# Criss-cross attention: own queries and keys projected from high and low fp32r parts, with two and one loaded lines in turn

## The diff under test

One loaded line fewer in every second group: even groups load two lines and turn two, odd groups load one and turn three. The buffers of turned lines become a ring of eight single lines. The own half of each tile is split into a high fp32r part (ScalarE, own_high) and a low one (GpSimd, own_low). They are kept in t_hi and t_lo, the buffers which the second stage uses for the transposed sums, one half of each for even and one for odd groups. The weights of queries and keys are split once at the start. The own projection takes three fp32r products for each of four blocks of channels, in place of one fp32 product. In ScalarE's pass g, own_high of group g + 4 stands after keep_turned of group g + 3; in GpSimd's pass g, own_low of group g + 2 stands ahead of keep_own of group g.

```diff
--- before.py
+++ after.py
@@ -37,8 +37,10 @@
 NC = WH // LINES
 TILE = LINES * C
 GP = LINES * P
-LOADED = 2
-TURNED = LINES - LOADED
+LOADED = (2, 1)
+LOADED_MOST = max(LOADED)
+TURNED_TWO = 2 * LINES - sum(LOADED)
+TURNED_ALL = H // LINES // 2 * TURNED_TWO
 PAIRS = LINES // 2
 OWN = LINES * WH
 HALF = WH // 2
...
@@ -46,7 +48,7 @@
 L_RING = 3
 C_RING = 3
 S_RING = 2
-T_RING = 3
+T_RING = 8
 O_RING = 4
 PAD = 1024
 AHEAD = 7
...
@@ -93,7 +95,19 @@
 
     def turned(self, r):
 
-        return self.n * TURNED + r - LOADED
+        first = self.n // 2 * TURNED_TWO + self.s * (LINES - LOADED[0])
+        return first + r - LOADED[self.s]
+
+    def turned_lines(self):
+
+        return range(LOADED[self.s], LINES)
+
+    def turn_free(self, r):
+
+        if self.turned(r) < T_RING:
+            return 0
+        return next(g.line(r2) + 1 for g in map(Group, range(self.n)) for r2 in g.turned_lines()
+                    if g.turned(r2) == self.turned(r) - T_RING)
 
     def all_line(self, r):
 
...
@@ -122,8 +136,8 @@
 
 
         tiles = sb("tiles", [P, X_RING, TILE])
-        x_lines_in = sb("x_lines_in", [P, L_RING, LOADED * C])
-        x_turned = sb("x_turned", [P, T_RING, TURNED * C])
+        x_lines_in = sb("x_lines_in", [P, L_RING, LOADED_MOST * C])
+        x_turned = sb("x_turned", [P, T_RING, C])
 
         x_hi = sb("x_hi", [P, LINES, C], F32R)
         x_lo = sb("x_lo", [P, LINES, C], F32R)
...
@@ -139,6 +153,8 @@
         xb = sb("xb", [P, LINES, C])
         ost = sb("ost", [P, 2, TILE])
         wqk = sb("wqk", [P, CK, P])
+        wqk_hi = sb("wqk_hi", [P, CK, P], F32R)
+        wqk_lo = sb("wqk_lo", [P, CK, P], F32R)
         wv_hi = sb("wv_hi", [P, CK, C], F32R)
         wv_lo = sb("wv_lo", [P, CK, C], F32R)
         gbv = sb("gbv", [P, C])
...
@@ -234,9 +253,20 @@
         def x_tile(g):
             return tiles[:, g.n % X_RING, :]
 
+        def own_part(buffer, g, ck=None):
+
+            v = buffer[:, :, :].rearrange("p r n -> p (r n)")[:, g.s * CK * OWN:(g.s + 1) * CK * OWN]
+            v = v.rearrange("p (m n) -> p m n", n=WH)
+            return v if ck is None else v[:, ck * LINES:(ck + 1) * LINES]
+
+        def own_tile(g, ck=None):
+
+            v = x_tile(g).rearrange("p (m n) -> p m n", n=P)[:, :, 0:WH]
+            return v if ck is None else v[:, ck * LINES:(ck + 1) * LINES]
+
         def x_row(g, r):
-            if r >= LOADED:
-                return x_turned[:, g.n % T_RING, (r - LOADED) * C:(r - LOADED + 1) * C]
+            if r >= LOADED[g.s]:
+                return x_turned[:, g.turned(r) % T_RING, :]
             return x_lines_in[:, g.n % L_RING, r * C:(r + 1) * C]
 
         def x_col_slot(c):
...
@@ -275,7 +305,10 @@
                 if g.n >= L_RING:
 
                     sp.wait_ge(z_mm, (g.n - L_RING + 1) * LINES)
-                sp.dma_start(x_lines_in[:, g.n % L_RING, :], x_lines[g.n]).then_inc(xt_in[g.n % L_RING], 16)
+                first = g.s * LOADED[0] * C
+                size = LOADED[g.s] * C
+                sp.dma_start(x_lines_in[:, g.n % L_RING, 0:size],
+                             x_lines[g.n // 2, :, first:first + size]).then_inc(xt_in[g.n % L_RING], 16)
 
             def load_cols(c):
                 if c.n < C_RING:
...
@@ -408,6 +441,12 @@
                         nc.gpsimd.tensor_copy(own[half_rows(odd), g.n * PAIRS + pair],
                                               new[half_rows(pair), odd]).then_inc(own_ok, 1)
 
+            def own_low(g, ck=None):
+
+                pool.wait_ge(own_hi_ok, ck + 1 if g.n == 0 else g.n + CK)
+                nc.gpsimd.tensor_tensor(own_part(t_lo, g, ck), own_tile(g, ck), f32(own_part(t_hi, g, ck)),
+                                        ALU.subtract).then_inc(own_lo_ok, 1)
+
             def xc_low(c, r):
 
                 pool.wait_ge(xch_ok, c.line(r + 1))
...
@@ -426,7 +465,14 @@
                 nc.gpsimd.tensor_tensor(wv_lo[:, ck, :], xb[:, ck, :], f32(wv_hi[:, ck, :]),
                                         ALU.subtract).then_inc(wv_split, 1)
 
+            for ck in range(CK):
+                own_low(row(0), ck)
+            own_low(row(1))
             for g in range(NR):
+                if row(g + 2):
+
+                    wait(pool, own_ok, g * 4)
+                    own_low(row(g + 2))
                 keep_own(row(g))
 
             pool.wait_ge(own_ok, NR * 4)
...
@@ -446,6 +492,16 @@
 
         @block.scalar
         def _(act):
+            def own_high(g, ck=None):
+                if g.n == 0:
+                    act.wait_ge(x_first[ck], 16)
+                else:
+
+                    act.wait_ge(x_in[g.n % X_RING], (g.loads(X_RING) - (g.n % X_RING == 0)) * 16)
+
+                wait(act, qk_mm, g.n - 1)
+                nc.scalar.activation(own_part(t_hi, g, ck), own_tile(g, ck), ACT.Copy).then_inc(own_hi_ok, 1)
+
             def keep_lower(g):
                 if g.n == 0:
 
...
@@ -488,7 +544,7 @@
             def keep_turned(g, r):
 
                 act.wait_ge(xt_mm, g.turned(r) + 1)
-                wait(act, z_mm, (g.n - T_RING + 1) * LINES)
+                wait(act, z_mm, g.turn_free(r))
                 nc.scalar.activation(x_row(g, r), ps_t[0][:, :], ACT.Copy).then_inc(turned_ok[0], 1)
 
             def xc_high(c, r):
...
@@ -504,6 +560,9 @@
             def zt_high(c, r):
 
                 act.wait_ge(zt_mm, c.line(r + 1))
+                if c.n == 0:
+
+                    act.wait_ge(qk_mm, NR)
                 wait(act, y_mm, c.line(r) - LINES + 1)
                 nc.scalar.activation(t_hi[:, r, :], ps_t[r % 2][:, :], ACT.Copy).then_inc(zth_ok, 1)
 
...
@@ -517,6 +576,12 @@
                 act.wait_ge(wv_in, 16)
                 nc.scalar.activation(wv_hi[:, ck, :], xb[:, ck, :], ACT.Copy).then_inc(wv_hi_ok, 1)
 
+            act.wait_ge(w_in, 16)
+            nc.scalar.activation(wqk_hi[:, :, :], wqk[:, :, :], ACT.Copy).then_inc(wsplit, 1)
+            for ck in range(CK):
+                own_high(row(0), ck)
+            own_high(row(1))
+            own_high(row(2))
             for g in range(-3, NR):
                 keep, weigh, turn = row(g + 2), group(g + 1), row(g + 3)
                 if keep:
...
@@ -527,9 +592,11 @@
                     row_factor(weigh)
                 if weigh:
                     pt_high(weigh)
-                for r in range(LOADED, LINES):
-                    if turn and turn.turned(r) % 2 == 0:
+                for r in turn.turned_lines() if turn else ():
+                    if turn.turned(r) % 2 == 0:
                         keep_turned(turn, r)
+                if g >= -1 and row(g + 4):
+                    own_high(row(g + 4))
                 if WV_SPLIT <= g < WV_SPLIT + 2:
                     wv_high(2 * (g - WV_SPLIT))
                     wv_high(2 * (g - WV_SPLIT) + 1)
...
@@ -555,6 +622,9 @@
 
         @block.vector
         def _(dve):
+            dve.wait_ge(wsplit, 1)
+            nc.vector.tensor_tensor(wqk_lo[:, :, :], wqk[:, :, :], f32(wqk_hi[:, :, :]), ALU.subtract).then_inc(wsplit, 1)
+
             def scale_bias():
 
                 dve.wait_ge(b_in, 2 * 16)
...
@@ -650,7 +720,7 @@
             def keep_turned(g, r):
 
                 dve.wait_ge(xt_mm, g.turned(r) + 1)
-                wait(dve, z_mm, (g.n - T_RING + 1) * LINES)
+                wait(dve, z_mm, g.turn_free(r))
                 nc.vector.tensor_copy(x_row(g, r), ps_t[1][:, :]).then_inc(turned_ok[1], 1)
 
             def zt_low(c, r):
...
@@ -713,8 +783,8 @@
                 if now:
                     keep_sums(now, 0)
                     keep_sums(now, 1)
-                for r in range(LOADED, LINES):
-                    if turn and turn.turned(r) % 2 == 1:
+                for r in turn.turned_lines() if turn else ():
+                    if turn.turned(r) % 2 == 1:
                         keep_turned(turn, r)
                 if g == WV_SPLIT:
                     scale_bias()
...
@@ -762,7 +832,7 @@
         def _(pe):
 
             pe.wait_ge(const_ok, 3)
-            pe.wait_ge(w_in, 16)
+            pe.wait_ge(wsplit, 2)
 
             def x_block(g, ck):
                 return x_tile(g)[:, ck * GP:(ck + 1) * GP].rearrange("p (r n) -> p r n", r=LINES)
...
@@ -786,8 +856,12 @@
 
             def project_own(g):
                 for ck in range(CK):
-                    last = nc.tensor.matmul(ps_y[g.s][:, 0:OWN].rearrange("p (r n) -> p r n", r=LINES), wqk[:, ck, :],
-                                     x_block(g, ck)[:, :, 0:WH], start=ck == 0, stop=ck == CK - 1)
+                    pe.wait_ge(own_lo_ok, ck + 1 if g.n == 0 else g.n + CK)
+                    bank = ps_y[g.s][:, 0:OWN].rearrange("p (r n) -> p r n", r=LINES)
+                    nc.tensor.matmul(bank, wqk_hi[:, ck, :], own_part(t_hi, g, ck), start=ck == 0, stop=False)
+                    nc.tensor.matmul(bank, wqk_lo[:, ck, :], own_part(t_hi, g, ck), start=False, stop=False)
```

(14 more changed lines are left out.)

## The program it belongs to

```python
B, C, H, W = (4, 512, 128, 128)
q = jnp.einsum('oc,bchw->bohw', Wq, x) + bq[None, :, None, None]
k = jnp.einsum('oc,bchw->bohw', Wk, x) + bk[None, :, None, None]
v = jnp.einsum('oc,bchw->bohw', Wv, x) + bv[None, :, None, None]
energy_H = jnp.einsum('bchw,bciw->bhwi', q, k)
energy_H = jnp.where(diag, -jnp.inf, energy_H)
energy_W = jnp.einsum('bchw,bchj->bhwj', q, k)
attn = jax.nn.softmax(jnp.concatenate([energy_H, energy_W], axis=-1), axis=-1)
attn_H, attn_W = (attn[..., :h], attn[..., h:])
out = jnp.einsum('bciw,bhwi->bchw', v, attn_H)
out = out + jnp.einsum('bchj,bhwj->bchw', v, attn_W)
return gamma[0] * out + x
```

## Where the time went without the edit

| | before |
|---|---|
| median of 3 runs | 520.16 us (518.97 to 520.88) |
| the profiled execution | 518.95 us, span 517.4 us |
| PE, PEld | 480.7 us (93%), 362.8 us (70%) |
| DVE, ACT, POOL | 306.1 us (59%), 190.3 us (37%), 219.7 us (42%) |
| memory read, written | 85.39 MB, 33.55 MB |

### One profiled run, no edit

The page is one execution under the profiler, slowest core; times in us unless marked ns, Lnnn a source line. Parts: engine busy times, 40 slices in busy tenths (PEclk is TensorE's granted clock), DMA queues, the critical chain, the costliest instruction groups (busy, mean ns, idle before and its releaser), DMA issues.

```text
span 517.4 us, 10608 instructions; the slowest of 8 cores (513.9 to 517.4 us)
## 1 busy us (share of the span) xinstructions
PE 480.7 (93%) x3010; PEld 362.8 (70%) x3010; DVE 306.1 (59%) x613; ACT 190.3 (37%) x549; POOL 219.7 (42%) x268
## 2 busy tenths in 40 slices
PE   2999998999899989865999999999999999999997
PEld 1767666666666656523888888887888888888885
DVE  0355544554434555246767686767676777677773
ACT  0544333433323333251542344334442444244410
POOL 1222212222222222172645665575547554656570
PEclk9999999999989999886999999999999999999999
DMA  7999999999999999976444575447544764467222
GB/s 192 311 332 319 319 325 315 321 324 319 313 326 319 311 312 262 319 259 166 162 148 174 168 245 177 155 159 244 191 148 151 244 225 141 155 214 241 86 82 82
DMA packets 26766, 119.71 MB, mean 231 GB/s; under 512 B 3262, under 2 KB 3262, under 8 KB 16606
## 3 DMA queue, kind: packets, MB, share of 16 engines
q1 hardware_dynamic: 26710, 119.03, 70.9%
HBM read 85.39 MB, written 33.55 MB: 230 GB/s over the span
## 4 chain that ended last, share of the span: by engine, by line
PE 69%; DMA 26%; DVE 1%; issue 1%; ACT 1%; SPq 0%; DVEq 0%; ACTq 0%
DMA x_lines_in<-x_lines 25%; PE ps_y L900 11%; PE ps_y L902 11%; PE ps_y L901 11%; PE ps_z L848 7%; PE ps_t L890 6%; PE ps_y L789 5%; PE ps_z L875 3%; PE ps_z L873 3%; PE ps_z L874 3%; PE ps_p L834 2%; PE ps_y L782 2%; PE ps_t L856 2%; PE ps_e L813 2%; DMA tiles<-x_rows 2%
## 5 line engine op out<-in xcount | busy, mean ns | idle before, releaser
L414 POOL TENSOR_TENSOR x_lo<-tiles,x_hi 128x512 fp32r<-128x512 f32 x64 | 82.5, 1291 | 109.6 <-ACT x_hi L501 109.6
L408 POOL COPY qk_own<-qk_row 64x128 f32<-64x128 f32 x128 | 51.4, 402 | 170.6 <-DVE qk_row L577 157.8
L900 PE MATMUL ps_y<-wv_hi,t_hi 128*128 128x512 f32 x256 | 105.9, 414 | 0.2 <-DVE t_lo L659 0.2
L902 PE MATMUL ps_y<-wv_hi,t_lo 128*128 128x512 f32 x256 | 100.5, 392 | 0.0
L901 PE MATMUL ps_y<-wv_lo,t_hi 128*128 128x512 f32 x256 | 99.8, 390 | 0.0
L508 ACT ACTIVATE t_hi<-ps_t 128x512 fp32r<-128x512 f32 x64 | 38.0, 594 | 148.9 <-PE ps_t L890 148.8
L654 DVE COPY x_turned<-ps_t 128x512 f32<-128x512 f32 x32 | 22.1, 691 | 109.9 <-PE ps_t L856 109.9
L420 POOL TENSOR_TENSOR xb<-tiles,gbv 128x512 f32<-128x512 f32 x64 | 82.5, 1291 | 1.2 <-DVE ost L689 1.2
L689 DVE SCALAR_TENSOR_TENSOR ost<-ps_y,scale,xb 128x512 f32<-128x512 f32 x64 | 47.9, 749 | 45.5 <-PE ps_y L902 44.4
L789 PE MATMUL ps_y<-tiles,wqk 128*128 128x256 f32 x256 | 65.4, 399 | 0.0
L659 DVE TENSOR_TENSOR t_lo<-ps_t,t_hi 128x512 fp32r<-128x512 f32 x64 | 44.1, 689 | 26.7 <-ACT t_hi L508 26.7
(11 more groups left out here) (65 smaller groups left out, 686.6 us busy)
## 6 DMA issues: line engine op xcount, KB each, us to landing
tiles<-x_rows SPq DMA_DIRECT2D x31, 1024.0 KB, 17.8
x_lines_in<-x_lines SPq DMA_DIRECT2D x32, 512.0 KB, 17.5
row_sums<-ost SPq DMA_DIRECT2D x64, 256.0 KB, 14.7
tiles<-x_cols SPq DMA_DIRECT2D x16, 1024.0 KB, 8.7
tiles<-row_sums SPq DMA_DIRECT2D x15, 1024.0 KB, 6.7
out<-ost SPq DMA_DIRECT2D x15, 1024.0 KB, 4.8
tiles<-x_rows SPq DMA_DIRECT2D x4, 256.0 KB, 7.9
xb<-w_v SPq DMA_DIRECT2D x1, 1024.0 KB, 20.1
```

The costliest lines, as they stand in the source:

```text
L408: nc.gpsimd.tensor_copy(own[half_rows(odd), g.n * PAIRS + pair], new[half_rows(pair), odd]).then_inc(own_ok, 1)
L414: nc.gpsimd.tensor_tensor(x_lo[:, r, :], x_col(c, r), f32(x_hi[:, r, :]), ALU.subtract).then_inc(xcl_ok, 1)
L900: nc.tensor.matmul(bank, t_hi[:, r, l], wv_hi[:, ck, :], start=ck == 0, stop=False)
L902: last = nc.tensor.matmul(bank, t_lo[:, r, l], wv_hi[:, ck, :], start=False, stop=ck == CK - 1)
```

## Timing with the edit

The edit cost 2.8% of the run time.

The changed kernel takes 534.38 us (median of 4 runs, 533.91 to 544.75) against 519.57 us (518.82 to 520.88) before: ratio 1.0283, 95% interval 1.0265 to 1.0301, slower. In some runs a part of the cores, mostly one die, was granted a lower clock (0.94 and less) and took longer; with own_high moved and with the uneven lines alone this was so in every run, so these two are told by the spans of the cores at a clock of 0.99 (the change: 529.9 to 532.6 us; the kernel before in the runs beside them, at 0.975 to 0.99: 512.1 to 519.0).

The account below looks back on a forecast made before the run. A new loop between TensorE, ScalarE and GpSimd was to bound the first stage at about 7.2 us a group: 17 us, plus 2 at the start, less 3 at the stage's end, so 520 + 16 = 536 us, range 520 to 550.

Parts of the forecast that it names:

- The loop: First stage, one project_own to the next through own_high and own_low: about 7.2 us a group against 6.63, TensorE idle before project_own.
- Terms of the loop: Products 1.4, transposed exps 0.25, transposes 0.9 mean, copy 0.2 and 0.60, own_high 1.0, own_low 2.5, hand-overs 0.3 us.
- the twelve products: Own projection on TensorE, three fp32r products of four 256-column pieces: about 1.4 us in place of 1.92.
- the start: Start of the kernel, where the first groups are split before they can be projected: costs about 2 us.
- the end of the stage: End of the first stage, where lines, columns and stored sums crowd: emptier queues give back some 3 us.
- the queues: Transfer queues, emptier after the change: they give back some 3 us at the end of the first stage.
- The gain that was set against it: First stage without the loop: TensorE 5.8 us and transfers 6.2 us a group, a gain of 0.45 us a group.
- At the same rate: First-stage transfers: a group's traffic falls from 2 MB to 1.875 MB, giving 6.2 us at the earlier kernel's rate.

## Afterwards

### Why the prediction was right, and which of its terms were off

The forecast was 536 us in a range of 520 to 550, and the kernel takes 534.38 (ratio 1.0283, interval 1.0265 to 1.0301). Its main step was a closed loop that the change makes between engines, and that is the main cause: with ScalarE's making of the high parts (own_high) moved ahead of its copies, and no work taken away, the cores at a granted clock of 0.99 take 505.2 to 507.7 us, where with the change they take 529.9 to 532.6 and with the kernel before 512.1 to 519.0.

- **The loop sets the pace.** TensorE may not project a group before GpSimd has its low part; GpSimd waits for ScalarE's high part; and ScalarE makes that only after it has copied the turned lines of the group before, which TensorE turns only after projecting that group. Forecast at about 7.2 us a group; measured 7.26 over 27 groups, against 6.63 before. In the chain the loop alone ends last in three of every four groups (8.17, 7.09 and 6.66 us in one such four), and TensorE waits for own_low 23 times in the 32 groups. In the fourth, 7.1 us, TensorE's own work with its wait for a bank is just as long, where the forecast had the loop above it in every group. The Trainium skill, PSUM — Partial Sum Buffer, section Engine vs sequencer instructions, says that the queues of ScalarE, VectorE and GpSimd are strict FIFO. By that rule, the trace agrees: the tile of a group is asked for more than 20 us ahead and lands 8.6 us later, and ScalarE waits for no tile from 20 to 215 us; still own_high starts only behind the copy that is written ahead of it (copy 105.73, own_high 106.22).
- **All of own_low is on it.** With GpSimd's making of the low parts (own_low) done twice over, the second pass took 2.5 us more per group, though GpSimd had room. The kernel took 654.79 us, more than that alone gives, as TensorE's clock fell too (0.68 to 0.78).
- **Terms of the loop.** Two were mis-sized and offset one another in part: the twelve products took 1.66 us (101.74 to 103.40), not 1.4, since the first of them takes 0.36 us in the chain and the others 0.12; own_low took 2.36, not 2.5. That the forecast's mean fell so close to 7.26 is luck in part, with terms that miss by 0.1 to 0.3 us.
- **The sum.** Forecast: the loop 17, the start 2, the end of the stage 3 given back, 16 in all. Measured by spans: 17.0 (27 times 0.63), 1.2 and 4.3, that is 13.9 of the 14.6. What was given back came from two waits of the kernel before for x_lines, 2.47 and 1.82 us, and from its TensorE at a clock of 0.88 in that stretch (1.00 after), of which the forecast had only the queues.
- **The gain that was set against it was too large.** The prediction gave TensorE 5.8 us a group without the loop, and the transfers 6.2, so 0.45 us of gain. With the loop open (own_high moved) TensorE sets the pace, at 6.43: the products take 0.25 more than forecast, and in each group of three turned lines the third waits some 0.65 us until the copy of the first has emptied its bank, 0.33 a group; 5.8 + 0.25 + 0.33 = 6.4. That wait was in the loop's sum, but was left out of TensorE's own. It also explains why the uneven lines alone, with the projection left in fp32, changed next to nothing (513.2 to 516.6 us on the cores at a clock of 0.99): TensorE lost there what the transfers gave.
- **"At the same rate" did not hold either, though it did no harm here.** The prediction took the transfers' rate from the kernel before. The split's work beside that kernel, with its results unused, made it 534.85 us: full transfers fell from 320 GB/s to 299 to 314. In the change itself the queues are not full (280 GB/s from 20 to 210 us, share 0.95) and TensorE waits for no x_lines, so the loop binds there. The fp32r projection with two loaded lines in each group, at 532.63 us, waits for both on its slowest core (x_lines 19.1 us, own_low 10.4); with own_high moved as well it took 532.57.

What it is in the split that slows the transfers stays open: its reads and writes in SBUF, or the timing of the requests, were not told apart.

### What to carry to other kernels

When work is split off to other engines ahead of a matmul, write down the loop from one matmul to the next, through every engine's order of instructions, and add up its durations: an engine that is busy 55% of the time can set the pace. Place such a step by what it waits for, ahead of work of the same engine that depends on the current pass. Moving two lines of code was worth some 25 us. It is worth that only where the loop binds: with two loaded lines in every group, where TensorE waits for its transfers, the same move brought nothing (532.57 us against 532.63).

### What the runs showed of the hardware that was not expected

- Full transfers became slower when the engines had more to do. With a 1.06 us copy on ScalarE and a 2.36 us subtraction on GpSimd added per group, and the same traffic, they went from 320 to between 299 and 314 GB/s. One core of each neighbouring pair kept 310 to 314, the other 299 to 302; before, all eight had 319 or 320. The Trainium skill, SBUF — State Buffer, section Terms, says that transfers and engines reach SBUF by separate ports and cannot conflict there. This run shows a slower rate at a DMA share of 0.98 to 0.99, not where it comes from, so it neither bears that out nor speaks against it.
- With TensorE waiting 2.8 us in front of the own projection of each group (the low parts made twice over), its granted clock over 40 us stretches was 0.68 to 0.78 of 2.4 GHz, while with the change (waits of about 1.1 us in most groups) it stayed at 1.00. A group took 11.4 us against 7.26, 4.1 more, and only 2.5 of them are the added work.
